# Masked experts: all tokens through every expert, or tokens sorted by expert

### Which function is being tuned?

```python
def _L0_ffn_ref(x, weight, scale, expert_masks, router_w):
    logits = jnp.einsum('bsd,ed->bse', x, router_w)
    probs = jax.nn.softmax(logits, axis=-1)
    top1_w = jnp.max(probs, axis=-1)
    top1_idx = jnp.argmax(probs, axis=-1)
    w_q = jnp.clip(jnp.round(weight / THRESH), -1.0, 1.0)
    w_scaled = w_q * scale[:, None]
    ...
    def body(out, inputs):
        e_idx, mask_e = inputs
        y = jnp.einsum('bsi,oi->bso', x, w_scaled * mask_e)
        sel = (top1_idx == e_idx)[..., None]
        out = jnp.where(sel, y * top1_w[..., None], out)
        return (out, None)
    out, _ = jax.lax.scan(body, out0, (jnp.arange(E), expert_masks))
    return out
...
x = _layernorm(x + _L0_ffn_ref(x, L0_ffn_weight, L0_ffn_scale, L0_ffn_expert_masks, L0_ffn_router_w), axis=-1)
```

### Which lines change?

All 32 expert matrices are built first and kept in SBUF (`w`, 64 KB in each partition); VectorE builds the last four pairs, GpSimd the others. Small matmuls with triangular and full ones count how many tokens before each one chose the same expert. Each expert gets as many 64-row blocks as its tokens need, 47 blocks at most in all. GpSimd scatters the token rows with eight indirect DMAs into `sorted_rows` in DRAM (blanked with zeros in the first attention). SyncE reads them back in six chunks of 512 rows. TensorE transposes a chunk, and multiplies each 64-row block by one expert's matrix; the columns of `w` that it reads are given by a register that is loaded from `column`. ScalarE copies the results out, SyncE stores them to `y_sorted` in DRAM, and GpSimd gathers them by token with eight indirect DMAs. VectorE scales, weights and adds them to `x`. The loads of the next attention's first weights now stand behind the mask loads. The diff shows the new lines; those taken out are in the functions printed above.

```diff
+        c.sorted_rows, c.s_blank = nc.dram_tensor("sorted_rows", (CHUNKS * BANK, D), F32, kind="Internal").ap(), c.sem("blank")
...
+                    if not rope and g == 2:
+                        blank = c.idle[:].bitcast(F32).unsqueeze(1).broadcast_to([P, CHUNKS * BANK // P, D])
+                        sp.dma_start(c.sorted_rows.rearrange("(t p) d -> p t d", p=P), blank).then_inc(c.s_blank, 16)
...
+    def __init__(self, c, name, like=None, base=0):
+        self.c, self.nc, self.base = c, c.nc, base
+        self.s_tr, self.s_hi, self.s_lo = (like.s_tr, like.s_hi, like.s_lo) if like else (c.sem(f"{name}_{n}") for n in ("tr", "hi", "lo"))
...
+SLOTS0 = 64
+TILES0 = 47
+CHUNK = BANK // SLOTS0
+CHUNKS = -(-TILES0 // CHUNK)
...
+    DVE_PAIRS = range(12, PAIRS)
+    YBANKS, YSTEPS = 4, -(-TILES0 // 2)
+    MAGIC = 12582912.0
...
+        turned2 = Transposed(c, "b_turned")
+        s_xt, s_xt_hi, s_xt_lo = turned2.s_tr, turned2.s_hi, turned2.s_lo
+        XT = 2 * KC
+        turned3 = Transposed(c, "b_turned", turned2, XT + CHUNKS * KC)
+        router = Router(c, "b_router", sb, c.rt, EXPERTS0, (c.banks[4], c.banks[6]), c.banks[5])
...
+        chosen = sb("chosen", [P, NT + 1, EXPERTS0], BF16)
...
+        raw = [sb(f"raw{i}", [P, 2, KC, D])[:] for i in range(2)]
+        raw += [flat_of(c.kv[:]).rearrange("p (e k d) -> p e k d", e=2, k=KC), c.kvt[:].rearrange("p (e k d) -> p e k d", e=2, k=KC)]
+        masked = [sb(f"masked{i}", [P, 2, KC, D], BF16)[:] for i in range(2)]
+        masked += [flat_of(spare[:]).bitcast(BF16).rearrange("p (e k d) -> p e k d", e=2, k=KC) for spare in (c.clipped, c.ffn_weight)]
+        RAW, MASKED = len(raw), len(masked)
+        w = sb("w", [P, KC, EXPERTS0, D], F32R)
+        w_flat = w[:].rearrange("p k e d -> p (k e d)")
+        scratch = f32(w[:, 0])
+
+        sorted_x = [flat_of(c.kv[:]).rearrange("p (t d) -> p t d", d=D), c.kvt[:].rearrange("p (t d) -> p t d", d=D)]
+        staged = [raw[i][0:SLOTS0].rearrange("p e k d -> p (e k d)") for i in range(2)]
+        got = c.sim
+        hits = flat_of(c.sim[0:1])[:, 0:TILES0 * EXPERTS0].rearrange("p (j e) -> p j e", e=EXPERTS0)
+        y_sorted = nc.dram_tensor("y_sorted", (TILES0 * SLOTS0, D), F32, kind="Internal").ap()
...
+                def load(pair):
+                    if pair >= RAW:
+                        if pair - RAW in DVE_PAIRS:
+                            sp.wait_ge(s_masked_dve, pair - RAW - DVE_PAIRS.start + 1)
+                        else:
+                            sp.wait_ge(s_masked, pair - RAW + 1)
+                    for e in range(2):
+                        sp.dma_start(raw[pair % RAW][:, e], a["L0_ffn_expert_masks"][2 * pair + e].rearrange("(k p) i -> p k i", p=P)).then_inc(s_raw[pair % RAW], 16)
+                def sorted_load(q):
+                    if q >= 2:
+                        sp.wait_ge(s_xt, XT + KC * (q - 1))
+                    sp.dma_start(sorted_x[q % 2], c.sorted_rows[slots_of(q)].rearrange("(t p) d -> p t d", p=P)).then_inc(s_sorted[q % 2], 16)
+                def store(r):
+                    tiles = range(4 * r, min(4 * r + 4, TILES0))
+                    sp.wait_ge(s_y, min(2 * r + 2, YSTEPS))
+                    rows = slice(tiles.start * SLOTS0, tiles.stop * SLOTS0)
+                    sp.dma_start(y_sorted[rows].rearrange("(u p) d -> p u d", p=SLOTS0),
+                                 staged[r % 2][:, 0:len(tiles) * D].rearrange("p (u d) -> p u d", d=D)).then_inc(s_stored[r % 2], 16)
+                for pair in range(RAW):
+                    load(pair)
                 sp.dma_start(numbers[:], a["numbers"]).then_inc(s_numbers, 16)
+                for pair in range(RAW, PAIRS):
+                    load(pair)
                 weights.first_loads(sp)
...
+                sp.wait_ge(s_scattered, 16 * NT)
+                sp.wait_ge(s_masked, DVE_PAIRS.start)
+                sp.wait_ge(s_masked_dve, len(DVE_PAIRS))
+                sorted_load(0)
+                sorted_load(1)
+                for q in range(CHUNKS):
+                    if q + 2 < CHUNKS:
+                        sorted_load(q + 2)
+                    for r in range(2 * q, 2 * q + 2):
+                        store(r)
             @block.gpsimd
             def _(pool):
...
+                def mask(pair):
+                    pool.wait_ge(s_raw[pair % RAW], (pair // RAW + 1) * 32)
+                    if pair >= MASKED:
+                        pool.wait_ge(s_turned, pair - MASKED + 1)
+                    wide = c.tern[:].unsqueeze(1).broadcast_to([P, 2, KC, D])
+                    nc.gpsimd.tensor_tensor(masked[pair % MASKED], raw[pair % RAW], wide, ALU.mult).then_inc(s_masked, 1)
                 norm1.roots(pool, c.one_less)
...
+                for pair in range(0, 2):
+                    mask(pair)
                 norm2.roots(pool)
...
+                for pair in range(2, DVE_PAIRS.start):
+                    mask(pair)
+                pool.wait_ge(c.s_blank, 16)
+                pool.wait_ge(s_place, 1)
+                for t in range(NT):
+                    nc.gpsimd.indirect_dma_start(c.sorted_rows, bass.IndirectOffsetOnAxis(place[:, t:t + 1], 0), c.x[:, t], None).then_inc(s_scattered, 16)
                 weights.first_splits(pool)
                 weights.second_splits(pool)
...
+                for i in range(2):
+                    pool.wait_ge(s_stored[i], 16 * CHUNKS)
+                for t in range(NT):
+                    nc.gpsimd.indirect_dma_start(got[:, t], None, y_sorted, bass.IndirectOffsetOnAxis(place[:, t:t + 1], 0)).then_inc(s_got[t // (NT // 2)], 16)
...
+                def turn(pair):
+                    if pair in DVE_PAIRS:
+                        pe.wait_ge(s_masked_dve, pair - DVE_PAIRS.start + 1)
+                    else:
+                        pe.wait_ge(s_masked, pair + 1)
+                    if pair >= 2:
+                        pe.wait_ge(s_w, pair - 1)
+                    bank = c.banks[pair % 2][:].bitcast(BF16)
                     for k in range(KC):
                         for e in range(2):
                             for o in range(KC):
                                 at = k * 2 * D + e * D + o * P
...
+                                last = nc.tensor.transpose(bank[:, at:at + P], masked[pair % MASKED][:, e, o, k * P:(k + 1) * P], c.ident_bf[:])
                     last.then_inc(s_turned, 1)
...
+                def rank():
+                    pe.wait_ge(s_chosen, 1)
+                    out = c.banks[7][:, 0:(NT + 1) * EXPERTS0]
+                    nc.tensor.matmul(out, earlier[:], flat_of(chosen[:]), start=True, stop=False)
                     for t in range(NT):
...
+                        later = NT - t
+                        last = nc.tensor.matmul(out[:, (t + 1) * EXPERTS0:], every[:], chosen[:, t:t + 1].broadcast_to([P, later, EXPERTS0]), start=False, stop=t == NT - 1)
+                    last.then_inc(s_rank, 1)
+                def turn_chunk(q):
+                    pe.wait_ge(s_sorted[q % 2], 16 * (q // 2 + 1))
+                    if q >= 2:
+                        pe.wait_ge(s_xt_lo, XT + KC * (q - 1))
+                    for k, bank in enumerate(chunk_banks(q)):
+                        for t in range(BANK // P):
+                            last = nc.tensor.transpose(bank[:, t * P:(t + 1) * P], sorted_x[q % 2][:, t, k * P:(k + 1) * P], c.ident[:])
+                        last.then_inc(s_xt, 1)
+                def products(q):
+                    pe.wait_ge(s_xt_lo, XT + KC * (q + 1))
+                    first_tile, stop = q * CHUNK, min((q + 1) * CHUNK, TILES0)
+                    _, columns = nc.values_load_multi_w_load_instructions(column[0:1, first_tile:first_tile + CHUNK], engines=[mybir.EngineType.PE], min_val=0, max_val=(EXPERTS0 - 1) * D,
+                                                                          skip_runtime_bounds_check_because="VectorE counts at least 0 experts and takes at most the last")
+                    for j in range(first_tile, stop):
+                        m = j // 2
+                        if j % 2 == 0 and m >= YBANKS:
+                            pe.wait_ge(s_y, m - YBANKS + 1)
+                        out = c.banks[m % YBANKS][0:SLOTS0, j % 2 * D:(j % 2 + 1) * D]
+                        at = chunk_cols(q).start + j % CHUNK * SLOTS0
                         for k in range(KC):
...
+                            moving = w_flat[:, bass.ds(columns[j - first_tile] + k * EXPERTS0 * D, D)]
+                            nc.tensor.matmul(out, c.xt_hi[:, k, at:at + SLOTS0], moving, start=k == 0, stop=False)
+                            last = nc.tensor.matmul(out, c.xt_lo[:, k, at:at + SLOTS0], moving, start=False, stop=k == KC - 1)
+                        if j == tiles_of(m)[-1]:
+                            last.then_inc(s_out, 1)
+                for pair in range(0, 3):
+                    turn(pair)
+                norm1.wait(pe, 1)
```

(186 more changed lines are left out.)

85 lines of the change are left out of this document (5 added, 80 removed).

### Where does the old version spend its time?

The page is one execution under the profiler, slowest core; times in us unless marked ns, Lnnn a source line. Parts: engine busy times, 40 slices in busy tenths (PEclk is TensorE's granted clock), DMA queues, the critical chain, the costliest instruction groups (busy, mean ns, idle before and its releaser), DMA issues. The chain is left out here.

```text
span 966.4 us, 15802 instructions
## 1 busy us (share of the span) xinstructions
PE 885.7 (92%) x4982; PEld 748.8 (77%) x4982; DVE 674.3 (70%) x1869; ACT 410.4 (42%) x1173; POOL 492.2 (51%) x399
## 2 busy tenths in 40 slices
PE   7889999999998679999968999999997689999995
PEld 5778888888887457777737888888886468888885
DVE  4796696696685679888876677687673755555555
ACT  4273564464464121111035666566664632323222
POOL 5864764764501332224335565465550238777773
PEclk9999999999998879999989999999999789999998
DMA  6122022022000421220000111101100001111111
GB/s 194 58 88 85 5 87 88 1 88 88 1 23 1 131 88 65 65 65 22 1 27 1 50 51 50 50 1 50 50 23 26 8 12 56 42 49 49 49 38 44
DMA packets 48105, 47.58 MB, mean 49 GB/s; under 512 B 4832, under 2 KB 39600, under 8 KB 48048
## 3 DMA queue, kind: packets, MB, share of 16 engines
q1 hardware_dynamic: 48048, 46.87, 15.5%
HBM read 45.81 MB, written 1.05 MB: 48 GB/s over the span
## 5 line engine op out<-in xcount | busy, mean ns | idle before, releaser
L827 ACT ACTIVATE a_probs<-bank,a_neg_peak 128x128 f32<-128x128 f32 (+1 forms) x256 | 103.4, 429 | 86.7 <-DVE a_neg_peak L935 86.7
L1391 DVE SCALAR_TENSOR_TENSOR b_acc<-bank,b_gate,b_acc 128x256 f32<-128x256 f32 x256 | 111.5, 480 | 14.0 <-PE bank L1302 8.0
L1301 PE MATMUL bank<-b_w,xt_hi 128*128 128x512 f32 x256 | 103.2, 403 | 1.5 <-DVE b_acc L1391 1.3
L1302 PE MATMUL bank<-b_w,xt_lo 128*128 128x512 f32 x256 | 101.6, 397 | 0.0
L855 ACT ACTIVATE a_probs<-a_probs,a_row_inv 128x128 f32<-128x128 f32 (+1 forms) x256 | 91.9, 447 | 19.0 <-DVE a_row_inv L943 19.0
L935 DVE CUSTOM_DVE_ANT_0 bank<-bank,causal 128x128 f32<-128x128 f32 (+1 forms) x256 | 82.5, 394 | 15.1 <-PE bank L697 14.6
L833 ACT ACTIVATE a_probs_t<-bank 128x512 f32<-128x512 f32 x96 | 53.9, 596 | 77.2 <-PE bank L717 77.2
L1506 POOL TENSOR_TENSOR d_h_lo<-d_h,d_h_hi 128x512 fp32r<-128x512 f32 x40 | 51.9, 1298 | 52.7 <-ACT d_h_hi L1625 39.2
L1711 DVE TENSOR_TENSOR d_h<-d_silu,bank 128x512 f32<-128x512 f32 x40 | 27.5, 688 | 73.0 <-PE bank L113 72.9
L736 PE MATMUL bank<-a_probs_t,a_vals 128*128 128x256 f32 x256 | 76.5, 380 | 0.0
L1259 POOL TENSOR_TENSOR b_masked<-b_raw,tern 128x1024 bf16<-128x1024 f32 x16 | 34.3, 2149 | 81.5 <-PE bank L1290 81.5
(11 more groups left out here) (267 smaller groups left out, 2570.4 us busy)
## 6 DMA issues: line engine op xcount, KB each, us to landing
b_raw<-_L_ffn_expert_masks_dram SPq DMA_DIRECT2D x32, 256.0 KB, 2.8
d_raw<-in_L_ffn_we_dram SPq DMA_DIRECT2D x48, 128.0 KB, 2.2
a_raw_k<-in_L_attn_w_k_dram SPq DMA_DIRECT2D x8, 512.0 KB, 6.4
a_raw_q<-in_L_attn_w_q_dram SPq DMA_DIRECT2D x8, 512.0 KB, 5.6
a_raw_v<-in_L_attn_w_v_dram SPq DMA_DIRECT2D x8, 512.0 KB, 7.3
a_raw_o<-in_L_attn_w_o_dram SPq DMA_DIRECT2D x8, 512.0 KB, 3.6
a_raw_q<-in_L_attn_Wq_dram SPq DMA_DIRECT2D x8, 512.0 KB, 4.5
a_raw_o<-in_L_attn_Wo_dram SPq DMA_DIRECT2D x8, 512.0 KB, 3.6
```

The source lines that it names most:

```text
L827: nc.scalar.activation(probs[s % 2][:, i, at:at + width], c.banks[i][:, at:at + width], ACT.Exp, bias=neg_peak[:, n:n + 1], scale=-1.0, ac ...
L1301: nc.tensor.matmul(out, c.xt_hi[:, k, cols], w[j][:, k], start=k == 0, stop=False)
L1302: last = nc.tensor.matmul(out, c.xt_lo[:, k, cols], w[j][:, k], start=False, stop=k == KC - 1)
L1391: last = nc.vector.scalar_tensor_tensor(acc[e][:, t], c.banks[t % RING][:, e * D:(e + 1) * D], g, acc[e][:, t], ALU.mult, ALU.add)
```

### How long did it take before?

| What | Value |
|---|---|
| time, median of 3 runs | 968.99 us (968.09 to 971.58) |
| time of the profiled execution | 968.16 us |
| its span in the profile | 966.4 us |
| TensorE busy in the span | 885.7 us (92%) |
| VectorE busy | 674.3 us (70%) |
| GpSimd busy | 492.2 us (51%) |
| ScalarE busy | 410.4 us (42%) |
| mean granted TensorE clock | 0.967 |
| bytes moved by DMA | 47.58 MB, 49 GB/s |

### Faster or slower?

Run time went down by 4.4%.

The changed kernel takes 927.12 us (median of 4 runs, 921.96 to 930.73) against 969.62 us for the kernel before (968.09 to 971.58): a ratio of 0.956, 95% interval 0.951 to 0.961, and 42.5 us less. The profiled execution took 930.73 us, the slowest of the four, so its span shows 37.5 us of the gain.

A forecast was written before the change was run, and what follows sets the result against it. The prediction took VectorE and TensorE to bind the loop of about 132 us together. A serial chain summing to 99 us replaces it, a gain of 33, and normalising may return 3 more: 932 us, range 908 to 956.

The forecast's parts named there:

- serial chain of 99 us: What replaces the expert loop: preparing matrices, routing, scatters, first chunk, products, store, gathers and adding, 99 us against 132.
- VectorE and TensorE bind the loop together: Old expert loop, 7.97 us per pair: VectorE adds for 7.40 us beside TensorE's 32 matmuls and waits 0.57 us.
- Matrices and places ready 12 us behind the gate: Start of the chain: matrices ready 8 us behind the gate, then a dozen small routing operations of 4 us.
- VectorE's normalising beside GpSimd may return 3 us: Second norm, ahead of the chain: VectorE's normalising beside GpSimd may return 3 us more than the gain of 33.
- Scatter and gather, eight indirect DMAs each, 14 us each: Rows moved out and back: estimated 1.5 us per indirect DMA with issues overlapped, 14 us each way with the last landing.
- Products, 45 us: Expert products: 188 matmuls 22 us, transposes of six chunks 8 us, register reads and hand-overs an estimated 15 us.
- First chunk, store and last addition, 7 + 4 + 3 us: Reading, turning and splitting the first chunk 7 us; last copy and store 4 us; scaling and adding 3 us.
- The norm behind it is unchanged: Behind the chain: the norm and the attention after it were forecast as unchanged.

### Why the prediction held, and where its steps missed

**The main cause, as forecast.** The kernel got 42.5 us faster because each token is multiplied by one expert instead of 32: 512 matmuls of 512 columns, 0.23 us apart, 118 us, became 188 of 256 columns, 0.12 us apart, 22.4 us. With the 188 issued five times over, and all else as changed, the kernel took 1007.57 us, slower than before. The prediction said that a loop of about 132 us goes and a serial chain of 99 us comes, and forecast 932 us; the chain measured 84.5 us in the trace, and the time was 927.12. That the two times lie only 5 us apart is in part luck: the chain was 14.5 us shorter than its sum, while the profiled execution lost 2 us in the norm behind the chain and 8 us outside the stage, none of which was forecast.

**"VectorE and TensorE bind the loop together": wrong.** The prediction read VectorE's 7.40 us of additions, in the old loop's period of 7.97 us per pair of experts, as its need. With half the additions the kernel before stayed at 968.13 us, and with half the matmuls VectorE added without a gap at 6.27 us a pair. TensorE alone set the 7.97 us, with 32 matmuls and 8 transposes; VectorE, fed piece by piece, only looked busy at TensorE's pace. The total did not suffer, since both engines' work went; halving the matmuls alone gave 22.9 us.

**"Matrices and places ready 12 us behind the gate" was 13.3; "VectorE's normalising beside GpSimd may return 3 us": wrong, it lost time.** (The gate was the last step of the routing before.) The second norm's normalising of the eight tiles, before and after (shortest, median and longest in ns; first and last start in us), and GpSimd's masks after (timeline):

```profile
L1124 DVE TENSOR_SCALAR x<-x,b_b_norm_mv,b_b_norm_rstd x8: 383/410/2214, 336.8 to 343.0; 128x256 f32<-128x256 f32 x8
```

```profile
L1511 DVE SCALAR_TENSOR_TENSOR x<-x,b_b_norm_mv,b_b_norm_rstd x8: 450/1406/2345, 340.9 to 349.4; 128x256 f32<-128x256 f32 x8
```

```profile
342.57 2.11 POOL L1345 TENSOR_TENSOR clipped<-kv,tern 128x1024 bf16<-128x1024 f32 x1
344.64 2.30 POOL L1345 TENSOR_TENSOR ffn_weight<-kvt,tern 128x1024 bf16<-128x1024 f32 x1
346.90 4.57 POOL L1345 TENSOR_TENSOR b_masked<-b_raw,tern 128x1024 bf16<-128x1024 f32 x2
```

After, four of the eight ran ahead of these masks, in 1.64 us together, and four beside them, in 9.08 us: 2.34 us each, about as long as a mask. Before, only two met a mask, at 2.21 us each, as GpSimd stopped after two; the other six took 0.38 to 0.41. So the time was lost to the masks that now run on without a pause, and hardly to the new form of the instruction (2.34 against 2.21 us). The additions just ahead lost too: four took 1.67 us together before the first masks began, and the other four 3.76 us, as two of them met a mask. Together the normalised tokens came 6.4 us later, counted from the stage's start (351.8 and 343.4 us, the stage having begun 2 us later): 2.1 us by the additions and 4.2 by the normalising. The Trainium skill's page "SBUF — State Buffer", section "Who interferes with whom", has it that a VectorE instruction with two inputs in SBUF contends with a GpSimd instruction that reads SBUF. The trace agrees for the additions and the new normalising, which have two tensor inputs: up to 2.34 us beside a mask against 0.48 without. Holding the masks back was not tried.

The prediction let the matrices be ready by GpSimd's masks and one load. In the trace GpSimd's masks end at 364.5 us, but VectorE's last four begin only behind its choice of the experts, at 364.7, and the places come behind them; TensorE's turns of the later matrices are queued behind the matmuls that count the choices. So the late tokens went into the chain. VectorE's small preparations beside the masks added to it: they kept it until 360.2 us, 1.7 us after the router's last matmul.

**Scatter and gather, eight indirect DMAs each, 14 us each: 13.1 and 12.0.** The estimate of 1.5 us for one indirect DMA was close to the 1.27 us at which they issue. With plain transfers in their place the kernel took 910.45 us, so some 13 to 17 us of the gain is given back to placing rows by computed indices.

**Products, 45 us: 30.1.** This is the term that was mis-sized. Its matmuls were right (22 us forecast, 22.4 measured). Its guess of 15 us for register reads and hand-overs was worked out from no row: TensorE waited 3.1 us in all, for the loads of two chunks of 512 sorted rows, and of the registers nothing shows but 0.33 us at one of the five changes of chunk, which the profile puts down to issue. The transposes, forecast at 8 us for six chunks, are most of the other 4.6 us, since only four chunks' transposes fall into this stretch.

**First chunk, store and last addition, 7 + 4 + 3 us: 7.5, 4.8 and 3.7.** Right in kind and nearly in size.

**"The norm behind it is unchanged": off by 2 us.** While the gathers run, TensorE stands still for 15.2 us, and the granted clock of that stretch and the next is 0.66 to 0.67 on average, a mix of its two levels, 2.4 GHz (1.00) and 1.2 GHz. The sixteen transposes behind it take 3.67 us; in the kernel before two groups of eight took 1.1 us each. With TensorE kept at work through the wait the clock stayed at 1.00 and the stretch shrank from 12.7 to 10.8 us.

So of the 132.3 us from the gate to the last residual addition, 84.5 came back as the chain and about 2 us with the clock: 45.8 us in the stage. The profiled execution kept only 37.5 of them, since 8 us were lost elsewhere. Of the 6 us lost behind the stage, 3.5 fell where a weight load landed 2 us later than before; between the same two points of the second attention six other executions, three of them of the kernel before or a variant of it, took 209.3 to 213.3 us, the profiled one 215.2. What makes the loads vary was not settled.

### What carries over to other kernels?

Before judging which engine binds a loop, find its pace when it isn't fed piece by piece: VectorE's 7.40 us were 6.27 of need. When work is sorted by data, sum the chain of hand-overs first; here the multiplication is 22 us of an 84.5 us chain, and GpSimd's one-by-one indirect DMAs are the largest price found in it, about 13 us over plain transfers. Work that is moved ahead onto an idle engine should be priced by what it does to the neighbour's instructions beside it: here masks without a pause made four normalisings take 2.34 us each instead of 0.48. An engine that waits long ahead of a burst can be given idle work; for TensorE that was worth 2 us here.

### What did the runs show that was not expected?

- Columns read through a register cost nothing that shows: 188 products of 256 columns with 64 rows each start 0.119 us apart, and so do 940; the attention's matmuls of 256 columns without a register start 0.12 us apart.
- An indirect DMA of 128 rows of 1 KB takes GpSimd 0.96 us, and the next starts 1.27 us after it, in scatter and gather alike.
- VectorE's normalising with two SBUF inputs took 2.34 us a tile beside GpSimd's masks and 0.48 without them; the form before, with one tensor and two scalars, took 2.21 beside a mask and 0.41 without. The masks went on at 2.1 to 2.3 us each, against 2.15 before.
